# Cross attention of a gated block: one written-out pipeline over all pairs of heads instead of a loop over batches

**Profiler page.** One profiled execution on the slowest core, in us unless ns is written; L12 is line 12 of the kernel. 1 busy time (PEld: TensorE's weight loads), 2 busy tenths in 40 slices (PEclk: granted clock), 3 DMA queues, 4 the chain that ended last, 5 costly groups with the idle time before them and its releaser, 6 DMA issues. The chain is left out here.

```text
span 3209.4 us, 65205 instructions
## 1 busy us (share of the span) xinstructions
PE 2848.2 (89%) x23344; PEld 1992.8 (62%) x23344; DVE 2487.7 (78%) x4406; ACT 1568.8 (49%) x3865; POOL 1214.0 (38%) x1410
## 2 busy tenths in 40 slices
PE   5888888888789999999999999999599999999997
PEld 3666666666545555555555555555378888888886
DVE  5676767676678888888888888888398888887875
ACT  5576767676634444444444444444243434343432
POOL 2232323333335555555555555555112222222222
PEclk9999999999989999999999999999799999999998
DMA  2111111111000000000000000000797878888881
GB/s 93 38 36 38 36 38 36 38 36 39 26 30 32 31 25 30 29 33 32 26 31 32 33 32 29 32 32 19 190 223 163 204 173 203 180 199 186 188 193 47
DMA packets 94004, 249.58 MB, mean 78 GB/s; under 512 B 10176, under 2 KB 55872, under 8 KB 77376
## 3 DMA queue, kind: packets, MB, share of 16 engines
q1 hardware_dynamic: 93760, 246.39, 30.4%
HBM read 210.70 MB, written 35.65 MB: 77 GB/s over the span
## 5 line engine op out<-in xcount | busy, mean ns | idle before, releaser
L145 PE MATMUL b_shared<-expert_weights,b_srcT 128*128 128x512 f16 (+1 forms) x4032 | 923.8, 376 | 17.7 <-DVE b_mixed L997 16.3
L145 PE MATMUL c_acc<-output_weights,expert_weights 128*128 128x256 f16 x4096 | 683.7, 274 | 0.0
L145 PEld LDWEIGHTS b_shared<-expert_weights,b_srcT 128*128 128x128 f16 x4032 | 383.2, 98 | 418.0 <-issue 30.8
L145 PE MATMUL c_acc<-c_output_low,expert_weights 128*128 128x256 f16 x2048 | 561.8, 274 | 20.2 <-DVE expert_weights L1567 20.2
L1663 ACT CAST expert_weights<-c_gated 128x1024 f16<-128x1024 f32 x256 | 259.1, 1012 | 543.1 <-DVE c_gated L1560 325.2
L309 POOL TENSOR_SCALAR a_probs<-a_probs,a_inv_sum 128x256 f32<-128x256 f32 x512 | 240.4, 483 | 563.6 <-DVE a_inv_sum L366 562.1
L844 POOL TENSOR_TENSOR b_partial<-b_mixed 128x512 f32<-128x512 f32 x256 | 363.4, 1419 | 214.6 <-DVE b_mixed L997 195.2
L145 PEld LDWEIGHTS c_acc<-output_weights,expert_weights 128*128 128x128 f16 x4096 | 403.2, 98 | 50.5 <-issue 0.3
L1134 ACT ACTIVATE b_probs<-b_pair,b_neg_max 128x256 f32<-128x256 f32 x512 | 239.1, 475 | 369.9 <-DVE b_neg_max L1005 369.9
L1567 DVE TENSOR_TENSOR expert_weights<-c_gated,expert_weights 128x1024 f16<-128x1024 f32 x256 | 312.3, 1220 | 102.7 <-ACT expert_weights L1663 98.5
L1560 DVE TENSOR_TENSOR c_gated<-expert_weights,c_headsT 128x1024 f32<-128x1024 f32 x256 | 321.4, 1256 | 64.0 <-DMA expert_weights<-gateT_scratch 48.6
(11 more groups left out here) (130 smaller groups left out, 4673.7 us busy)
## 6 DMA issues: line engine op xcount, KB each, us to landing
expert_weights<-gateT_scratch SPq DMA_DIRECT2D x256, 512.0 KB, 11.8
headsT_scratch<-b_headsT SPq DMA_DIRECT2D x64, 256.0 KB, 2.4
c_headsT<-headsT_scratch SPq DMA_DIRECT2D x32, 512.0 KB, 12.0
a_raw_next<-in_b_weights SPq DMA_DIRECT2D x16, 656.0 KB, 4.0
b_raw_next<-in_c_wo SPq DMA_DIRECT2D x16, 512.0 KB, 3.6
a_x_in<-in_x SPq DMA_DIRECT2D x16, 256.0 KB, 3.5
a_ctx_raw<-in_ctxT SPq DMA_DIRECT2D x16, 256.0 KB, 3.6
a_mask<-in_mask SPq DMA_DIRECT2D x16, 256.0 KB, 2.7
```

Source lines behind the costliest of these rows:

```text
L145: mm = nc.tensor.matmul(out, lhs(a), rhs(b), start=(first and n == 0), stop=(last and n == len(PASSES) - 1))
```

**Old kernel.**

| what | before |
|---|---|
| time, median of 3 runs | 3206.71 us (3206.21 to 3209.46) |
| the profiled execution, its own time | 3211.2 us |
| its span in the profile | 3209.4 us |
| mean granted TensorE clock | 0.981 |
| PE busy | 2848.2 us (89%) |
| DVE busy | 2487.7 us (78%) |
| ACT busy | 1568.8 us (49%) |
| POOL busy | 1214.0 us (38%) |

**Reference program.**

```python
q, k, v = layernorm(x) @ Wq.T, ctx @ Wk.T, ctx @ Wv.T        # 16 heads of 64
probs = softmax(q @ k.T + mask, axis=-1)                     # one mask per batch
x = x + tanh(g_xattn) * (concat_heads(probs @ v) @ Wo.T)
```

**Change tried.** The heads of all batches become one pipeline of 128 pair steps (16 batches of 8 pairs), written out instead of looped. At step g TensorE computes the scores of pair g, the q and k projection of pair g+2, the output projection of pair g-3, the values times probabilities of pair g-2 and the transposes of pair g-1. The next batch's input transpose (at pair 3) and its four value products (at pairs 2, 4, 6 and 7) are spread over the steps, and the output is summed pair by pair into a bank of its own. The two heads of a pair share one reciprocal, one normalising group and one split. The weights come in eight halves, of which two are split ahead of the pipeline and six inside its first steps, each into its own buffer; the buffers of wv and wo lie in a part of `next_split` that is not yet in use. `xT`, `ctx`, `v` and the mask get two buffers, the probabilities go from four buffers of a head to two of a pair, and small semaphore increments (`settle`) fall away.

```diff
-        w_loaded = [sem("w_loaded0"), sem("w_loaded1")]
+        spare = next_split[:, HI, B // 2:B - 1, :].rearrange("p n m -> p (n m)")[:, 0:4 * WN].bitcast(F32)
+        raw_of = [raw[:, 0], raw[:, 1], spare[:, 0:WN], spare[:, WN:2 * WN]]
+        turned = ctx.enter_context(nc.psum_tensor("a_turned", [P, 2 * ST * S], F32))
+        out_ps, acc = bank("out"), bank("acc")
+        def extra_jobs(g):
+            i, j = g // PAIRS, g % PAIRS
+            names = [("v", 0, j)] if g < 4 else []
+            if i + 1 < B:
+                if j == 3:
+                    names.append(("xT", i + 1, 0))
+                elif j in (2, 4, 6, 7):
+                    names.append(("v", i + 1, (2, 4, 6, 7).index(j)))
+            return names
+        W_ORDER = [(0, 0), (1, 0), (2, 0), (0, 1), (1, 1), (2, 1), (3, 0), (3, 1)]
+        W_STEP = {0: (2, 3), 1: (4, 5), 2: (6, 7)}
...
 # VectorE
-            def batch(i, last):
-                for s in range(21):
...
+            for g in range(STEPS + 3):
+                i, j = g // PAIRS, g % PAIRS
+                if 0 <= g - 3:
+                    heads_low(g - 3)
+                if g < STEPS:
+                    add_mask(g, 0)          # waits scores(g), turned_done of pair g-2
+                if 0 <= g - 2 < STEPS:
+                    turned_low(g - 2)       # both heads, 128x1024
+                if g < STEPS:
+                    add_mask(g, 1)
+                for m in W_STEP.get(g, ()):
+                    weights_low(m)
+                if g + 2 < STEPS:
+                    job_low(("qk", g + 2, 0))
+                if g < STEPS:
+                    invert_sums(g)          # waits both exponentials of pair g
+                    for name in extra_jobs(g):
+                        job_low(name)
+                    if j == 0 and i + 1 < B:
                         moments_of(i + 1)
+                    if j == 1 and i + 1 < B:
                         normalise(i + 1)
+                    if j == 5:
+                        split_next(i)
+                if j == 2 and i > 0:
+                    add_residual(i - 1)
 # ScalarE
+            for g in range(STEPS + 3):
+                if 0 <= g - 3:
+                    heads_high_part(g - 3)
+                if 0 <= g - 2 < STEPS:
+                    turned_high_part(g - 2)
+                for m in W_STEP.get(g, ()):
+                    weights_high(m)
+                if g < STEPS:
+                    exponent(g, 0)
+                if g + 2 < STEPS:
+                    job_high(("qk", g + 2, 0))
+                if g < STEPS:
+                    exponent(g, 1)
+                    for name in extra_jobs(g):
+                        job_high(name)
...
 # TensorE
-            def batch(i, last):
-                for s in range(21):
...
+            turn_x(0)
+            project_qk(0)
+            project_qk(1)
+            for g in range(STEPS + 3):
+                if g < STEPS:
+                    scores(g)               # waits both masks of pair g-1
+                if g + 2 < STEPS:
+                    project_qk(g + 2)
+                if g >= 3:
+                    project_out(g - 3)      # adds into acc
+                if g < STEPS:
+                    for kind, i, n in extra_jobs(g):
+                        if kind == "xT":
+                            turn_x(i)
+                        else:
+                            project_v(i, n)
+                if 0 <= g - 2 < STEPS:
+                    weigh_values(g - 2)     # waits turned_read of pair g-2
+                if 0 <= g - 1 < STEPS:
+                    turn_probs(g - 1)
```

More of the change, by code:

```diff
@@ L179, in phase_cross_attention @@
         x1 = sb("x1", [P, ST, D])
-        mask_sb = sb("mask", [P, ST, S])
+        mask_sb = sb("mask", [P, 2, ST, S])
         ctx_raw = sb("ctx_raw", [P, DC, S])
-        ctx_sb = sb("ctx", [P, 2, DC, S], F16)
+        ctx_sb = sb("ctx", [P, 2, 2, DC, S], F16)
         stats = sb("stats", [P, ST, 6])
@@ new lines, in phase_cross_attention @@
+        order = [("xT", 0, 0), ("qk", 0, 0), ("qk", 1, 0)]
+        for g in range(STEPS):
+            if g + 2 < STEPS:
+                order.append(("qk", g + 2, 0))
+            order += extra_jobs(g)
+        number = {name: n for n, name in enumerate(order)}
+        jobs_done = [sem("jobs_done0"), sem("jobs_done1")]
+        jobs_free = [sem("jobs_free0"), sem("jobs_free1")]
+        W_ORDER = [(0, 0), (1, 0), (2, 0), (0, 1), (1, 1), (2, 1), (3, 0), (3, 1)]
+        W_STEP = {0: (2, 3), 1: (4, 5), 2: (6, 7)}
@@ new lines, in half_of, with parts @@
+        def half_of(flat, n, half):
+            if n < 3:
+                return flat.rearrange("p (c e) -> p c e", c=DC)[:, :, half * 512:(half + 1) * 512]
+            return flat[:, half * WN // 2:(half + 1) * WN // 2].rearrange("p (c d) -> p c d", d=D)
+        def parts(kind, at, n):
+            if kind == "xT":
+                return [xT[:, at % 2, k].rearrange("p c s -> p (c s)") for k in (HI, LO)], 1.0
+            if kind == "qk":
+                return [qkT[:, at % 2, k].rearrange("p a s -> p (a s)") for k in (HI, LO)], 1 / WS
+            return [v_sb[:, at % 2, k, n % 2, (n // 2) * 512:(n // 2 + 1) * 512] for k in (HI, LO)], 1 / WS
@@ L243, in load_mask, with load_next, load_weights @@
             def load_mask(i):
-                sp.dma_start(mask_sb[:], mask[i, :, :].rearrange("(t p) s -> p t s", p=P)).then_inc(mask_loaded, 16)
+                sp.dma_start(mask_sb[:, i % 2], mask[i, :, :].rearrange("(t p) s -> p t s", p=P))\
+                    .then_inc(mask_loaded[i % 2], 16)
             def load_res(i):
                 sp.dma_start(x_res[:], x[i, :, :].rearrange("(t p) d -> p t d", p=P)).then_inc(res_loaded, 16)
+            def load_next(i):
+                sp.dma_start(raw_next[:], next_source[i, :, :]).then_inc(next_loaded, 16)
+            def load_weights(n, half):
+                source = w[("wq", "wk", "wv", "wo")[n]].rearrange("(c p) e -> p c e", p=P)
+                if n < 3:
+                    source = source[:, :, half * 512:(half + 1) * 512]
+                else:
+                    source = source[:, half * PAIRS // 2:(half + 1) * PAIRS // 2, :]
+                sp.dma_start(half_of(raw_of[n], n, half), source).then_inc(w_loaded[n][half], 16)
             load_x(0)
             load_ctx(0)
[L251 to L262, removed]
+            for n, half in W_ORDER[0:2]:
+                load_weights(n, half)
+            load_mask(0)
+            for n, half in W_ORDER[2:]:
+                load_weights(n, half)
+            load_res(0)
             load_next(0)
-            def batch(i, last):
-                if not last:
+            for i in range(B):
+                if i + 1 < B:
                     sp.wait_ge(norm_done, i + 1)
@@ L273, in batch @@
                     load_ctx(i + 1)
+                    if i > 0:
+                        sp.wait_ge(masked, H * i)
+                        settle(sp, t)
+                    load_mask(i + 1)
+                if i > 0:
+                    sp.wait_ge(residual_done, i)
+                    settle(sp, t)
+                    sp.dma_start(x1_dram[i - 1, :, :].rearrange("(t p) d -> p t d", p=P), x1[:]).then_inc(x1_stored, 16)
+                    load_res(i)
+                if i + 1 < B:
                     sp.wait_ge(next_done, i + 1)
@@ L276, in batch @@
                     load_next(i + 1)
[L277 to L287, removed]
+            sp.wait_ge(residual_done, B)
@@ L289, in _ @@
+            settle(sp, t)
+            sp.dma_start(x1_dram[B - 1, :, :].rearrange("(t p) d -> p t d", p=P), x1[:]).then_inc(x1_stored, 16)
+            sp.wait_ge(x1_stored, 16 * B)
         @block.gpsimd
         def _(pool):
-            chain = Chain(pool_chain, 1, 1)
             def rstd_of(i):
                 pool.wait_ge(stats_done, i + 1)
-                settle(pool, t)
-                chain.inc(nc.gpsimd.tensor_scalar(rstd[:], moments[:, :, 1], EPS, None, ALU.add))
-                chain.wait(pool)
+                nc.gpsimd.tensor_scalar(rstd[:], moments[:, :, 1], EPS, None, ALU.add).then_inc(rstd_ready, 1)
+                pool.wait_ge(rstd_ready, i + 1)
@@ L299, in rstd_of, with ctx_low @@
                 nc.gpsimd.tensor_tensor(rstd[:], rstd[:], t.minus_half[:, 0:ST], ALU.pow).then_inc(rstd_done, 1)
[L301 to L310, removed]
+            def ctx_low(i):
+                pool.wait_ge(ctx_high, i + 1)
+                nc.gpsimd.tensor_tensor(ctx_sb[:, i % 2, LO], ctx_raw[:], ctx_sb[:, i % 2, HI], ALU.subtract)\
+                    .then_inc(ctx_split, 1)
@@ L311, in normalise_probs @@
+            def normalise_probs(g):
+                pool.wait_ge(sum_inverted, g + 1)
+                for k in range(2):
+                    for qt in range(ST):
+                        step = nc.gpsimd.tensor_scalar(probs[:, g % 2, k, qt, :], probs[:, g % 2, k, qt, :],
```

(202 more changed lines are left out.)

215 lines of the change are left out of this document (51 added, 164 removed).

**Forecast.** The prediction took cross attention to be bound by TensorE plus its waits for a chain over the other engines. From 3206.7 us it took 96 us for 16 batches and 10 for the start, giving 3101 us, between 3062 and 3142.

**After the run.** Faster: a run takes 4.0% less time than it did.

| what | before | after |
|---|---|---|
| time, median of 4 runs each | 3206.46 us (3205.51 to 3209.46) | 3077.62 us (3077.07 to 3078.17) |
| ratio, 95% interval | | 0.9597 (0.958 to 0.9613) |
| span of the profiled execution | 3209.4 us | 3075.3 us |
| PE busy | 2848.2 us (89%) | 2824.6 us (92%) |
| DVE busy | 2487.7 us (78%) | 2477.2 us (81%) |

A forecast was written before the change was run, and what follows sets the result against it.

The forecast's parts named there:

- sixteen batches of 46.5 us each: Cross attention: a batch takes 46.5 us instead of 52.50, so 16 batches save 16 x 6.0 = 96 us.
- 10 from the start: Start of cross attention: the first product waits until 41.14 us for the last weight; an earlier start saves another 10 us.
- the last batch: End of cross attention: counted among the 16 batches that save 6.0 us each, with no separate term.
- no engine is full: Cross attention, per batch: TensorE busy 44.2 us, VectorE 38.0, ScalarE 36.9; about 8 us are TensorE waiting for the others.
- the batch's own start and end: Batch boundary in cross attention: the change removes it, as pairs of the next batch follow at once.
- A wait of 1.79 us: Cross attention batch: TensorE waits 1.79 us for the normalised probabilities of the first heads.
- a projection of 1.38 us instead of 0.83: Cross attention batch: after the wait for the first heads' probabilities a projection runs at 1.38 us instead of 0.83.
- 44.2 us of work for TensorE: Cross attention: TensorE's floor stays near 44.2 us a batch, scaled from 50.48 us busy in a 60 us stretch.
- 2.3 us of waits: Cross attention: 2.3 us of waits left a batch, since VectorE has little slack in the fuller steps.
- fill steps which had only heads: Steps of cross attention: the value and output products fill steps that had only heads; no separate size.
- about 10 us of extra work: First pipeline steps: six halves of weights and the values of batch 0, about 10 us, after a start near 21 us.
- A chain of 6.8 us a step over VectorE and ScalarE: Mask, exponentials, reciprocal of two heads in sequence: 128 steps take 870 us against 840, total about 3227; slower given 0.05.

**Why the prediction was right in direction and too small.**

The forecast was 3101 us, a gain of 106: 96 from sixteen batches of 46.5 us each instead of 52.5, and 10 from the start. Measured were 3077.62 us, a gain of 128.8, within the range. The main cause is the overlap across the batch boundary, worth 107.0 us. That the sum came out within 23 us owes something to luck, as its terms missed in both directions: the fifteen batches up to the last saved 31.7 us more than forecast and the start about 4 more, while the last batch, counted as a saving of 6.0 us, took 8.0 longer.

**What bounds a batch, and what the change takes away.** It was said that no engine is full, that TensorE waits about 8 us a batch for a chain over the other engines, and that the change takes away the batch's own start and end. That held, and it is the main cause: with the pipeline emptied at each batch's end and all else of the change kept, the kernel took 3184.65 us, so the overlap across the batch boundary is worth 107.0 of the 128.8 us. In the trace of that run a batch took 51.25 us against 44.39, and the next phase began 104.1 us later. The new order within the steps gains nothing that shows in a batch without the overlap: the kernel before, with its increments left out, takes 51.25 to 51.27 us a batch, as long as the emptied pipeline. Whether the overlap would gain as much in the old order was not tried. The Trainium skill says in "Perfetto Trace Analysis", Optimization Strategy, that where the most contended engine changes over time, interleaving such stretches may improve performance. The trace shows the gain, 104.1 us, but in another case than that: TensorE stays the busiest engine, with 5.46 us of 9.55 while the pipeline empties, 9.06 of 11.50 while it fills and 25.08 of 25.95 between. These are the three stretches of that run (us, busy time of TensorE, its weight loads, VectorE, ScalarE and GpSimd, then the granted clock, the DMA share and GB/s):

```profile
538.00:547.55 9.55, 5.46 (x54) 3.72 (x53) 4.15 (x6) 2.82 (x5) 1.47 (x4) 1.00 0.04 15
547.55:559.05 11.50, 9.06 (x87) 6.30 (x86) 8.85 (x33) 7.67 (x25) 5.86 (x11) 1.00 0.15 48
559.05:585.00 25.95, 25.08 (x254) 18.56 (x255) 20.68 (x61) 21.20 (x56) 10.02 (x19) 1.00 0.14 47
```

One of the waits was read amiss. A wait of 1.79 us was put down to the first heads of a batch, and a projection of 1.38 us instead of 0.83 behind it was counted with the losses. The wait is for the probabilities of the fifth head, and the slower projection costs next to nothing. The next batch has the same wait and no slower projection, and is 52.37 us long instead of 52.50: it waits 8.47 us where the one with the slower products waits 7.06.

**The step that was mis-sized: 46.5 us for a batch.** It was put together from 44.2 us of work for TensorE and 2.3 us of waits; measured were 44.39 us. About half of the 2.1 us is the waits, which were 1.24 us. The other half is the work, 43.15 us (44.39 less the waits). The 44.2 us were scaled from the busy time of a 60 us stretch. These are the busy times of whole batches: two of the kernel before, one with the slower products and one without, one with the pipeline emptied, and one of the changed kernel (columns as above).

```profile
502.60:555.10 52.50, 45.44 (x429) 32.69 (x429) 37.35 (x127) 35.34 (x103) 17.09 (x35) 0.97 0.12 38
555.10:607.47 52.37, 43.90 (x429) 32.02 (x429) 37.35 (x127) 35.17 (x103) 17.07 (x35) 1.00 0.13 38
547.55:598.80 51.25, 43.85 (x430) 31.59 (x430) 37.08 (x109) 35.10 (x95) 18.28 (x35) 1.00 0.12 40
510.61:555.00 44.39, 43.15 (x429) 31.75 (x429) 36.43 (x110) 35.10 (x95) 18.28 (x36) 1.00 0.15 47
```

At a granted clock of 1.00 the busy time goes with the number of waits. It counts the end of the last matmuls ahead of each wait, which the next ones would have covered: a group of six lasts 0.82 us in its record, and the next starts 0.66 us after it when nothing is waited for. The same products count 43.85 us with eight waits (pipeline emptied) and 43.15 with two (the changed kernel), 0.12 us a wait. The kernel before has ten waits in such a batch; at that price the eight more would make 0.9 us, and 43.90 less 43.15 is 0.75. This is an estimate, as its products stand in another order. The Trainium skill, in "Perfetto Trace Analysis", Identifying the Most-Contended Engine, says that the busy share of matmuls is not a good measure of how close a kernel is to its roofline, because they are pipelined. The trace agrees that it misleads: the floor read from it was 1.05 us a batch too high.

**What the prediction did not count: the small increments.** The change also drops separate semaphore increments that stood between waits and operations. In the kernel before, with the loop written out and the increments left out, the time was 3185.54 us, 21.6 less; with the loop written out and the increments kept it was 3207.52, no change. So the loop was free and the increments were not. Together with the 107.0 us this about makes up the gain of 128.8 us, but the parts were measured in different schedules: what the increments would cost in the overlapped pipeline was not tried.

**The spread of the value products.** That the value products of the next batch would fill steps which had only heads was right, and worth more than a detail: with the four products together in a batch's last step, all else kept, the kernel took 3118.56 us, 40.9 more. Without such a product behind it, a wait of 0.87 us of TensorE for a split on VectorE, in the seventh step, is followed by one of 0.99, and in some batches a stretch at TensorE's lower clock comes behind them (granted clock 0.55 over 3.1 us). The overlap and the spread were taken away one at a time, so the 40.9 us are not to be added to the 107.0.

**The start.** The pipeline was put at about 21 us and its first scores came at 21.97; the first steps were said to carry about 10 us of extra work, and the first batch took 54.49 us (first scores at 21.97 and 76.46), 10.1 longer than a steady one. The saving of 10 us was slightly low. The first scores come 21.84 us earlier, but the first batch of the kernel before took 54.96 us (43.81 to 98.77), so this batch saves 0.5 us where a steady one saves 8.1; that leaves about 14. The reason given for it, the halves of the weights, of which six are split inside the first steps, is not borne out: with all eight split ahead of the pipeline the kernel took 3076.36 us, the same. Which of the other differences gives the start its 14 us, the loads in halves with a buffer for each or the values of the first batch inside the steps, was not tried.

**The end.** The last batch was counted like the others, as a saving of 6.0 us. It takes 8.0 us more than before, from its first scores to the next phase: there is no next batch to fill its steps, and three more steps must run dry.

**The other side.** A chain of 6.8 us a step over VectorE and ScalarE was named as the way to a slower kernel. Steps take 44.39 / 8 = 5.55 us on average, and TensorE's waits for VectorE's splits in two steps of eight, 0.87 and 0.37 us, are all that is left of it in a steady batch.

**What to carry to other kernels.**

Where a loop body is itself a pipeline, look at the waits of the bounding engine at its two ends: here seven waits, together 6.5 us a batch, went when the next batch's steps followed at once, and no other part of the rewrite that was measured came near that. Place independent products in the steps where that engine would wait, one to a step, rather than together: here that was worth 40.9 us. And read an engine's floor from the starts of its instructions in a stretch without waits, not from its busy share.

**What the runs showed of the hardware that was not expected.**

A separate semaphore increment between an engine's wait and its operation is not free when the wait lies on the chain: the first mask of a pair started 1.02 us after its scores with it and 0.87 us without, and leaving such increments out of the whole phase took 21.6 us off the kernel before. In the traces a plain batch was 0.73 us shorter (51.26 against 51.99), and three of the first 15 batches took 53.7 to 53.8 us with the increments and none without.

Two waits close to each other can cost more than their sum. With the four value products together in a batch's last step, TensorE idled 0.87 and 0.99 us with one group of products between; in some batches it then ran at a granted clock of 0.55 for 3.1 us, and such a batch took 48.0 instead of the 46.5 us of one with the same waits at a clock of 1.00. So the two waits alone do not decide it. In the changed kernel, where no second wait follows the 0.87 us, the granted clock was 1.00 in both 60 us stretches between 470 and 590 us.
